# Output projection in plain float32, epsilon on VectorE, and a later evacuation of the attention output

**Trace summary.** How to read it: one execution, slowest core, us unless ns; L and a number is a source line. 1 busy time by engine, 2 the same in 40 slices (tenths; PEclk the granted TensorE clock), 3 DMA queues, 4 the chain that set the end, 5 groups by cost and what they waited for, 6 DMA issues and landing times.

```text
span 984.8 us, 25857 instructions
## 1 busy us (share of the span) xinstructions
PE 885.3 (90%) x7184; PEld 710.7 (72%) x7184; DVE 780.4 (79%) x2264; ACT 754.2 (77%) x1829; POOL 678.6 (69%) x998
## 2 busy tenths in 40 slices
PE   6898989989999898989989898998989899898873
PEld 5576877867787687767768677776868778676653
DVE  5877896878789797887978788797878869788733
ACT  3766977879597786969879696987969788796934
POOL 2746666686766768767686876768677666867844
PEclk9899999999999999999999999999999999999986
DMA  6323131322224132222413223141322314222000
GB/s 180 99 63 90 44 87 44 94 74 70 61 69 101 43 93 57 77 72 64 101 48 87 62 72 77 59 101 53 81 68 67 82 48 101 64 70 59 22 23 22
DMA packets 56400, 70.17 MB, mean 71 GB/s; under 512 B 13488, under 2 KB 31536, under 8 KB 56368
## 3 DMA queue, kind: packets, MB, share of 16 engines
q1 hardware_dynamic: 55856, 68.73, 26.0%
q0 software_dynamic: 512, 1.05, 0.4%
HBM read 11.01 MB, written 8.39 MB: 20 GB/s over the span
## 4 chain that ended last, share of the span: by engine, by line
PE 65%; issue 12%; DVE 11%; ACT 6%; POOL 4%; SPq 1%; DMA 1%; DVEq 1%; POOLq 0%; ACTq 0%
PE pt_bank L361 16%; PE o_bank L377 12%; PE s_bank L354 10%; PE m L327 6%; PE m L329 5%; PE m L328 5%; ACT probs L596 4%; PE m L406 4%; DVE probs L742 3%; PE m L489 3%; PE m L400 3%; DVE xt_lo L722 2%; POOL probs L951 2%; DVE row_min L742 1%; DVE y L769 1%
## 5 line engine op out<-in xcount | busy, mean ns | idle before, releaser
L951 POOL TENSOR_SCALAR probs<-probs,rden 128x512 f32<-128x512 f32 x512 | 373.5, 741 | 213.0 <-DVE rden L748 207.3
L596 ACT ACTIVATE probs<-probs,row_min 128x512 f32<-128x512 f32 x512 | 369.1, 732 | 6.2 <-DVE row_min L742 6.2
L742 DVE CUSTOM_DVE_ANT_0 probs<-s_bank,mask 128x512 f32<-128x512 f32 x512 | 348.9, 682 | 14.0 <-PE s_bank L354 2.1
L361 PE MATMUL pt_bank<-ident,probs 128*128 128x128 f32 x2048 | 282.9, 277 | 33.7 <-POOL probs L951 28.6
L361 PEld LDWEIGHTS pt_bank<-ident,probs 128*128 128x128 f32 x2048 | 233.8, 142 | 61.8 <-POOL probs L951 47.5
L354 PE MATMUL s_bank<-k_stack,q_stack 96*128 96x512 f32 x512 | 209.5, 465 | 33.2 <-DVE row_min L742 27.7
L603 ACT COPY pt<-pt_bank 128x512 f32<-128x512 f32 x256 | 153.0, 598 | 85.2 <-PE pt_bank L361 84.3
L754 DVE COPY pt<-pt_bank 128x512 f32<-128x512 f32 x256 | 173.6, 678 | 26.5 <-PE pt_bank L361 26.1
L354 PEld LDWEIGHTS s_bank<-k_stack,q_stack 96*128 96x128 f32 x512 | 86.1, 191 | 92.6 <-DVE row_min L742 55.5
L377 PE MATMUL o_bank<-pt,v_cur 128*32 128x256 f32 x2048 | 126.8, 389 | 0.0
L985 POOL TENSOR_TENSOR edge<-edge,p1t 128x512 f32<-128x512 f32 x64 | 83.1, 1301 | 33.6 <-ACT p1t L613 33.6
(11 more groups left out here) (85 smaller groups left out, 1444.0 us busy)
## 6 DMA issues: line engine op xcount, KB each, us to landing
q_stack<-q_hi SPq DMA_DIRECT2D x256, 64.0 KB, 2.0
k_stack<-k_hi SPq DMA_DIRECT2D x248, 64.0 KB, 2.0
x_in<-in_x_dram SPq DMA_DIRECT2D x16, 512.0 KB, 3.4
q_stack<-q_lo SPq DMA_DIRECT2D x128, 64.0 KB, 2.0
out_dram<-z SPq DMA_DIRECT2D x16, 512.0 KB, 3.0
k_stack<-k_lo SPq DMA_DIRECT2D x120, 64.0 KB, 2.0
probs<-in_adj_dram SPq DMA_DIRECT2D x1, 1024.0 KB, 7.3
k_stack<-k_hi POOLq DMA_DIRECT2D x8, 64.0 KB, 2.6
```

The lines of the kernel that those rows point to most:

```text
L361: mm = nc.tensor.transpose(pt_bank[:, s, kt, :], probs[:, u % RING, s, kt * P:(kt + 1) * P], ident[:, :])
L596: nc.scalar.activation(p, p, ACT.Exp, bias=row_min[:, u % RING, s:s + 1], scale=-1.0, accum_out=den[:, u % RING, s:s + 1]).then_inc(exp_do ...
L742: nc.vector.tensor_tensor_reduce(probs[:, u % RING, s, :], s_bank[:, s, :], mask0[:, 2 * place(u)[1] + s, :], 1.0, TOP, ALU.add, ALU.min, ...
L951: nc.gpsimd.tensor_scalar(p, p, rden[:, u % RING, s:s + 1], 1.0, ALU.mult, ALU.mult).then_inc(normed, 1)
```

**Old kernel.**

| | before |
|---|---|
| median of 3 runs (range) | 983.36 us (982.12 to 984.65) |
| profiled execution, its own time | 986.63 us |
| its span in the profile | 984.8 us |
| TensorE matmul busy | 885.3 us (90%) |
| VectorE busy | 780.4 us (79%) |
| ScalarE busy | 754.2 us (77%) |
| GpSimd busy | 678.6 us (69%) |
| granted TensorE clock, mean | 0.978 |
| chain that ended last | PE 65%, issue 12%, DVE 11%, ACT 6%, POOL 4% |

**Computes.**

```python
# layer 0: x (16,512,256), 8 heads of 32
q, k, v = heads(x @ Wq.T + bq), heads(x @ Wk.T + bk), heads(x @ Wv.T + bv)
attn = softmax(where(adj == 0, -inf, q @ k.T / sqrt(32)))
x = layernorm(x + (merge(attn @ v) @ Wo.T + bo))          # eps 1e-5
# layer 1
h = x @ W                                                  # (16,512,128)
e = leaky_relu(h @ a[0] + (h @ a[1]).T, 0.2) - 1e9 * (1 - adj)
x = layernorm(x + concat([softmax(e) @ h, h]))
```

**Change tried.** The turned attention output is kept once, in float32, and multiplied with a float32 `Wo`: one matmul in place of three products. ScalarE still evacuates `o_bank`; VectorE no longer makes a low part. ScalarE's evacuation moves from ahead of the unit's two exponentials to behind them. In both layer norms VectorE adds epsilon in place to the variance, and GpSimd keeps only the power and the final scaling, which now subtracts the mean itself.

```diff
-        wo_hi = sb("wo_hi", [P, C, D], F32R)
-        wo_lo = sb("wo_lo", [P, C, D], F32R)
+        wo = sb("wo", [P, C, D])
...
-        ot_hi = sb("ot_hi", [P, C, N], F32R)
-        ot_lo = sb("ot_lo", [P, C, N], F32R)
+        ot = sb("ot", [P, C, N])
...
 # TensorE, out_projection(half, i)
                 for c in range(C):
-                    mm = three_products(m0[:, i * D:(i + 1) * D], ot_hi[:, c, rows], ot_lo[:, c, rows],
-                                        wo_hi[:, c, :], wo_lo[:, c, :], c == 0, c == C - 1)
+                    mm = nc.tensor.matmul(m0[:, i * D:(i + 1) * D], ot[:, c, rows], wo[:, c, :],
+                                          start=(c == 0), stop=(c == C - 1))
...
 # ScalarE
-                nc.scalar.copy(ot_hi[:, group, half * HALF:(half + 1) * HALF], o_bank[:, 0:HALF]
-                               ).then_inc(ot_hi_done, 1)
+                nc.scalar.copy(ot[:, group, half * HALF:(half + 1) * HALF], o_bank[:, 0:HALF]
+                               ).then_inc(ot_done, 1)
...
                     if has_main:
                         pt_copy0(g, u, b)
-                    if has_main and u % G == 0 and u > 0:
-                        ot_high(b, u // G - 1)
-                    if has_prev and u == 0:
-                        ot_high(c, U // G - 1)
                     for s in range(2):
                         if has_main and (u + EXP_LEAD < U or has_next):
                             exponential(g + EXP_LEAD, (u + EXP_LEAD) % U, s)
+                    if has_main and u % G == OT_STEP and u >= G:      # OT_STEP = 0
+                        ot_copy(b, u // G - 1)
+                    if has_prev and u == OT_STEP:
+                        ot_copy(c, U // G - 1)
                     beside(u)
...
 # VectorE
-            def ot_low(b, quad):
-                group, half = divmod(quad, C)
-                wait(dve, ot_hi_done, (U // G) * b + quad + 1)
-                cols = slice(half * HALF, (half + 1) * HALF)
-                nc.vector.tensor_tensor(ot_lo[:, group, cols], o_bank[:, 0:HALF], ot_hi[:, group, cols].bitcast(F32),
-                                        ALU.subtract).then_inc(ot_lo_done, 1)
...
+            def add_eps(moms, half, aggregated, before, done):
+
+                rows = slice(2 * half, 2 * half + 2)
+                wait_apart(dve, dve_passed, aggregated, before + 2 * half + 2)
+                nc.vector.tensor_scalar(moms[:, rows, 1], moms[:, rows, 1], EPS, None, ALU.add).then_inc(done, 1)
...
+                add_eps(moments, half, moments_done, 4 * b, eps_done)        # end of row_moments
...
+                add_eps(moments2, half, moments2_done, 4 * c, eps2_done)     # end of left_output
...
 # GpSimd
-            def inverse_deviation(norm, moms, rows, small, before):
-
-                nc.gpsimd.tensor_scalar(neg_mean[:, norm, rows], moms[:, rows, 0], -1.0, 1.0, ALU.mult, ALU.mult
-                                        ).then_inc(small, 1)
-                nc.gpsimd.tensor_scalar(var_eps[:, norm, rows], moms[:, rows, 1], EPS, 1.0, ALU.add, ALU.mult
-                                        ).then_inc(small, 1)
-                wait(pool, small, before + 2)
-                nc.gpsimd.tensor_tensor(rstd[:, norm, rows], var_eps[:, norm, rows], neg_half[:, rows], ALU.pow
-                                        ).then_inc(small, 1)
+            def inverse_deviation(norm, moms, rows, done):
+
+                nc.gpsimd.tensor_tensor(rstd[:, norm, rows], moms[:, rows, 1], neg_half[:, rows], ALU.pow
+                                        ).then_inc(done, 1)
...
-                    nc.gpsimd.tensor_scalar(x1[:, t, :], y[:, t, :], neg_mean[:, 0, t:t + 1], rstd[:, 0, t:t + 1],
-                                            ALU.add, ALU.mult).then_inc(x1_done, 1)
+                    nc.gpsimd.tensor_scalar(x1[:, t, :], y[:, t, :], moments[:, t, 0:1], rstd[:, 0, t:t + 1],
+                                            ALU.subtract, ALU.mult).then_inc(x1_done, 1)
```

More of the change, by code:

```diff
@@ L50, in gat_kernel @@
     NORM_LEAD = 1
+    OT_STEP = 0
     assert O1 == P and T == 4 and C == 2 and G == 4 and U % RING == 0
@@ L105, in gat_kernel @@
         moments = sb("moments", [P, T, 2])
-        neg_mean = sb("neg_mean", [P, 2, T])
-        var_eps = sb("var_eps", [P, 2, T])
         rstd = sb("rstd", [P, 2, T])
@@ L179, in gat_kernel @@
         pv_done = sem("pv_done")
-        ot_hi_done = sem("ot_hi_done")
-        ot_lo_done = sem("ot_lo_done")
+        ot_done = sem("ot_done")
         wo_done = sem("wo_done")
@@ L185, in gat_kernel @@
         moments_done = sem("moments_done")
-        norm_small = sem("norm_small")
+        eps_done = sem("eps_done")
+        rstd_done = sem("rstd_done")
         x1_done = sem("x1_done")
@@ L204, in gat_kernel @@
         moments2_done = sem("moments2_done")
-        norm2_small = sem("norm2_small")
+        eps2_done = sem("eps2_done")
+        rstd2_done = sem("rstd2_done")
         z_normed = sem("z_normed")
@@ L372, in pv @@
                     wait(pe, v_cur_done, C * b + group + 1)
-                wait(pe, ot_lo_done, quads_before)
+                wait(pe, ot_done, quads_before)
                 for kt in range(T):
@@ L443, in _ @@
             v_half(1, m2)
-            pe.wait_ge(w_lo_done, 4)
+            pe.wait_ge(w_hi_done, 4)
             for g in range(SCORE_LEAD):
@@ L468, in beside @@
                         if u == pe_step["wo_half1_tile0"]:
-                            wait(pe, ot_lo_done, 4 * c + 4)
+                            wait(pe, ot_done, 4 * c + 4)
                             wait(pe, y_done, 2 * c + 1)
@@ L530, in beside @@
                     if has_main and u == pe_step["wo_half0_tile0"]:
-                        wait(pe, ot_lo_done, 4 * b + 3)
+                        wait(pe, ot_done, 4 * b + 3)
                         if has_next:
@@ L614, in edge_parts, with ot_copy @@
                                      scale=ALPHA - 1.0).then_inc(edges_done, 1)
-            def ot_high(b, quad):
+            def ot_copy(b, quad):
                 group, half = divmod(quad, C)
@@ L642, in _ @@
             act.wait_ge(w_turned, 4)
-            nc.scalar.copy(wo_hi[:, :, :].rearrange("p c d -> p (c d)"), wo_turned).then_inc(w_hi_done, 1)
+            nc.scalar.copy(wo[:, :, :].rearrange("p c d -> p (c d)"), wo_turned).then_inc(w_hi_done, 1)
             for g in range(EXP_LEAD):
@@ L831, in _ @@
             qk_low(0, 3, k_lo, k_hi, 1, bias_k, m0)
[L832 to L835, removed]
             dve.wait_ge(s_v_bias, 16)
@@ L917, in iteration @@
                         pt_copy1(g, u, b)
[L918 to L921, removed]
                 if not has_main:
@@ L964, in first_norm @@
             def first_norm(c, half):
                 rows = slice(2 * half, 2 * half + 2)
-                wait_apart(pool, pool_passed, moments_done, 4 * c + 2 * half + 2)
-                inverse_deviation(0, moments, rows, norm_small, 6 * c + 3 * half)
+                wait_apart(pool, pool_passed, eps_done, 2 * c + half + 1)
+                inverse_deviation(0, moments, rows, rstd_done)
                 wait(pool, z_left_done, 4 * c - 2 + 2 * half)
-                wait_apart(pool, pool_passed, norm_small, 6 * c + 3 * half + 3)
+                wait_apart(pool, pool_passed, rstd_done, 2 * c + half + 1)
@@ L970, in first_norm @@
                 for t in (2 * half, 2 * half + 1):
-                    nc.gpsimd.tensor_scalar(x1[:, t, :], y[:, t, :], neg_mean[:, 0, t:t + 1], rstd[:, 0, t:t + 1],
-                                            ALU.add, ALU.mult).then_inc(x1_done, 1)
+                    nc.gpsimd.tensor_scalar(x1[:, t, :], y[:, t, :], moments[:, t, 0:1], rstd[:, 0, t:t + 1],
+                                            ALU.subtract, ALU.mult).then_inc(x1_done, 1)
             def second_norm(c, half):
                 rows = slice(2 * half, 2 * half + 2)
-                wait_apart(pool, pool_passed, moments2_done, 4 * c + 2 * half + 2)
@@ L977, in second_norm @@
-                inverse_deviation(1, moments2, rows, norm2_small, 6 * c + 3 * half)
-                wait_apart(pool, pool_passed, norm2_small, 6 * c + 3 * half + 3)
+                wait_apart(pool, pool_passed, eps2_done, 2 * c + half + 1)
+                inverse_deviation(1, moments2, rows, rstd2_done)
+                wait_apart(pool, pool_passed, rstd2_done, 2 * c + half + 1)
                 for t in (2 * half, 2 * half + 1):
-                    nc.gpsimd.tensor_scalar(z[:, t, :], z[:, t, :], neg_mean[:, 1, t:t + 1], rstd[:, 1, t:t + 1],
-                                            ALU.add, ALU.mult).then_inc(z_normed, 1)
+                    nc.gpsimd.tensor_scalar(z[:, t, :], z[:, t, :], moments2[:, t, 0:1], rstd[:, 1, t:t + 1],
+                                            ALU.subtract, ALU.mult).then_inc(z_normed, 1)
```

**Forecast.** TensorE was taken to bound most of a batch, idling only in the first seven units' stretch, where the other engines end its waits last. Terms +8 - 3 - 6 - 8 = -9 us, taken as -7 for overlap: 976 us, range 966 to 991.

**Effect.** Run time went up by 2.3%.

The changed kernel took 1005.70 us (median of 4 runs, 1004.25 to 1006.52), the kernel before 983.86 us beside it: a ratio of 1.0227, 95% interval 1.0208 to 1.0246. It is slower by 22 us, where -7 us was forecast.

The account below looks back on a forecast made before the run.

Parts of the forecast that it names:

- two operations of 0.19 us per half norm: GpSimd's small norm operations that the change removes: about 0.8 us per batch without gaps, half may count, -6 us.
- +8 us for TensorE: Output projection in plain float32: 13 us more TensorE work over 64 tiles, of which 6 to 9 us on the path.
- -6 us for VectorE's low parts: Low parts no longer made: 27 us of VectorE, a quarter in unit 0 on the path, about 6 us won.
- one gap of 0.63 us in unit 5: TensorE's wait for VectorE's mask; exponentials ahead of the evacuation should win most of it back, 16 x 0.5 = 8 us.
- The way to a slower time: TensorE's added work counts in full, first units' waits shift to another releaser, winning back 5 us: 991 us; slower 0.27.
- TensorE's 13 us: Added TensorE time in the output projection: 64 tiles, each 0.20 us longer in plain float32.
- VectorE's additions of epsilon: Small additions VectorE takes over in the norms: some 3 us, set against the 6 us from the low parts.
- 61 us: The span per batch as the prediction took it, about 61 us.

**Why the prediction was wrong.**

**The main cause.** GpSimd's norm scaling was rewritten from (y + negated mean) x rstd to (y - mean) x rstd, and the subtraction form takes 1216 ns where the addition form takes 549 ns, on the same 128x256 tile. With 128 scalings that is 85 us more of GpSimd. Putting an addition in the subtraction's place, with the same operands, took the changed kernel from 1005.7 to 953.7 us: 52 us, more than the whole loss of 22 us. (That kernel adds the mean, so its output is wrong and it only shows the time; the fastest kernel here that computes the right output has the plain projection, the later evacuation and the old norms, 966.6 us.)

**The step that failed.** The prediction counted what the norms' change removes from GpSimd, two operations of 0.19 us per half norm, as -6 us, and had no term for the large scaling behind them, whose first operation the diff changes from an addition to a subtraction. That term was 85 us of GpSimd, and it came out on the path. Without the subtraction the norm part is indeed a gain: with the other two parts in place the kernel took 966.6 us with the old norms and 953.7 us with the new norms and an addition. With the subtraction the same part costs 39 us in this company (966.6 to 1005.7 us) and 53 us alone (985.4 to 1038.0 us), where the time at the lower clock is longer too (51 us).

**Why a GpSimd that is busy 69% of the time can cost that much.** The scalings stand between two normalisings in GpSimd's program. Ahead of the turning of unit 4's probabilities TensorE already waited 1.75 us for them; now it waits 2.43 us. Over the whole run TensorE waited for GpSimd's probabilities for 11.0 us with the addition and for 44.7 us with the subtraction. In all its idle time grew by 25 us and its busy time by 27 us, of which 12 us are the products into `o_bank` (123.8 to 136.2 us), where the clock fell. The times between the quads' products, which stand in units 0, 4, 8 and 12 (starts in TensorE's timeline, sums over 15 intervals in the first row and 16 in the others), locate the 52 us between the two kernels that differ only in the operation:

| units | with addition | with subtraction |
|---|---|---|
| 0 to 3 | 211.9 us | 245.8 us |
| 4 to 7 | 213.5 us | 230.7 us |
| 8 to 11 | 230.8 us | 230.4 us |
| 12 to 15 | 215.5 us | 215.5 us |

All of it is in the half of the batch that holds the norms, and nothing in the other half.

**The clock has a share.** TensorE spent 41 us at the 1.2 GHz level between 60 and 930 us with the subtraction, and 7 us with the addition, all of them in the program's tail. In batches where the clock held, units 4 to 7 took up to 14.3 us with the subtraction; where it fell they took up to 15.2 us (once 15.6 us). Adding up these excesses, in units 0 to 3 too, gives 8 to 10 us; that is an estimate. The other 40 us or so stand in the batches with a full clock too: units 0 to 3 take 16.4 us there against 14.3 us with the addition, and units 4 to 7 take 14.3 against 13.6 us.

**The projection: right in the cost of a tile, open in its parts.** A tile was put at 0.90 us and took 0.86 us (0.70 us before). The prediction's net of +8 us for TensorE and -6 us for VectorE's low parts is +2 us; the plain projection alone, without the low parts, measured +1 us, within its interval of no change. No run has one of the two terms without the other, so the agreement does not show that either was right.

**The evacuation: right in kind, too small.** Moving ScalarE's copy behind the exponentials was put at -8 us, from one gap of 0.63 us in unit 5. On top of the plain projection it brought 20 us (986.5 to 966.6 us): 10.0 us in units 12 to 15 and 7.2 us in units 0 to 3 by the same table for those kernels. In units 12 to 15 nothing was expected, since TensorE was thought to be the limit there; but TensorE had waited 10.2 us for VectorE's mask in these units, and now waits 4.1 us. In units 4 to 7, where the gap had been counted, the sum hardly moves (230.5 to 229.7 us), and the clock is the reason. Where the clock held, these units took 13.6 us, against 14.5 us with the early evacuation, so the gap was won back and more. But in 10 of the 14 batches between the first and the last the clock fell and they took 14.7 to 15.2 us. So the forecast of -8 us missed two things: a gain in other units and a loss to the clock.

Moved alone, with VectorE's low part kept, it brought 6 us. VectorE's low part then waited 63.4 us for the later high part. The time at the lower clock is 38 us in both kernels with the later evacuation, so the 12 us between them are not in how long the clock was down; they stand in units 0 to 3 (223.1 against 213.7 us) and 8 to 11 (235.1 against 230.2 us). The two parts are worth more together: the plain projection by itself gives nothing, but it removes the consumer that would stall.

**The risk that was named was the wrong one.** The way to a slower time was seen in TensorE's 13 us. With the low parts gone they cost nothing on balance; with that work in place, the later evacuation and the old norms the kernel is 19 us faster than before.

**Small terms.** The two small GpSimd operations were put at 0.8 us per batch. There are four half norms in a batch, so they took 1.5 us (24.5 us in all), and a half of this would have been 12 us and not 6 us. VectorE's additions of epsilon were put at 3 us; they kept VectorE busy for 17.4 us, and what that costs on the path no run separates. A batch in the steady stretch takes 57.9 us before (426.2 to 484.1 us in the trace), not 61 us, which is the span over 16. None of this changes the sign of the outcome.

**Where the norm part with an addition gains its 13 us.** The gain is in units 4 to 7 (229.7 to 213.5 us), and the traces put it down to the clock. With the old norms these units took 13.6 us in the batches where the clock held and 14.7 to 15.2 us where it fell; with the new norms and an addition the clock fell in none before the tail, and they took 13.6 us in every batch between the first and the last. The time at the lower clock goes from 38 to 7 us. Ahead of the product in unit 4 TensorE's timeline with the new norms and an addition has two short waits in place of the one of 1.75 us:

```profile
424.49 0.66 PE L359 MATMUL pt_bank<-ident,probs 128*128 128x128 f32 x4 [0.62 <-POOL probs L942]
425.86 0.63 PE L359 MATMUL pt_bank<-ident,probs 128*128 128x128 f32 x4 [0.71 <-DVE pt L752]
426.42 1.93 PE L375 MATMUL o_bank<-pt,v_cur 128*32 128x256 f32 x32
```

Whether this split is what holds the clock stays open. So does why one form of GpSimd's scaling takes 2.2 times as long as the other.

**What to carry to other kernels.**

Before an operation code is changed on GpSimd, even to an algebraic twin, find a row of the same engine and the same kind of instruction with that very code; a saved small operation can't pay for a large one that doubles. An engine with 30% idle time still sets the pace where its work stands ahead of what the busy engine needs next. And when a wait is moved off one engine, look which other engine's program waits for the same result: the move and the removal of that consumer are worth more together than apart. Last, time won in one stretch can be lost to the clock in the next: compare batches where the clock held with batches where it fell before a gain is called small.

**What was not expected of the hardware.**

- GpSimd's tensor-scalar on 128x256 float32 takes 549 ns as add, multiply and 1216 ns as subtract, multiply. Multiply, multiply on 128x512 takes 741 ns. The Trainium skill (GPSIMD Engine Reference, Elementwise — side-by-side cycle accounting) gives 769 ns for a best case of 512 elements, and the multiply pair agrees within 4%. The subtraction, with half the elements, is far from it, which only these runs show.
- Subtraction is not slow on GpSimd as such: between two tensors of 128x512 a subtraction takes 1307 ns and an addition 1304 ns in the trace of the changed kernel. The cost is in the tensor-scalar form.
- VectorE's in-place addition of epsilon to 128x2 values takes 272 ns by its mean in the changed kernel and 368 ns with the addition on GpSimd, against 191 ns for the GpSimd operation that it replaces.
- After the same 2.43 us wait of TensorE the granted clock fell in one batch and held in another, with 3.49 and 1.93 us for the same 32 matmuls.
